# A four-layer decoder on 8 cores: scores in 32-row groups, a one-operation length mask, values by ScalarE, residual steps apart, no clock-keeping matmuls

## What was changed

- The scores of the heads of 8 go in four groups of 32 rows with four heads each. The keys are written four times (`k4`), two copies by GpSimd and two by ScalarE (before: four and four). A unit takes eight matmuls with 32 rows and 256 columns (before: four with 64 rows and 512 columns). The two units of a stream are one step: each has half of the columns of all four PSUM banks, and the step waits until both units of the stream before are read (this also at the sites with heads of 64). Each stream's key copies have their own place.
- The length mask of a stream is written by one VectorE operation of 128x512 (before: a 128x64 operation on VectorE and a 128x1024 one on GpSimd). Four mask matmuls with 512 columns serve a stream, two for each unit before, so the count stays.
- In layer 0 ScalarE copies the values from PSUM (before: VectorE), and the token mask is applied in the operation that adds the residual (before: in one of its own).
- The residual is a step of its own (`res`) behind the norm on GpSimd; where a bias follows the norm's own, the two are added once at the start, which saves one addition for each stream.
- All 92 `warm` matmuls are gone from the order, and the whole order of the steps is another one.

```diff
 HP = H // 2
-K8_LOW = HP // 2
+RG = 4
+HG = H // RG
+K4_LOW = 2
...
-q:0.1 k:0.1 zero_rows:3 q:0.2 lengths:0.1 scores:0.0 exp:0.0 input_turn:3 scores:0.1 k:0.2 scores:0.2 turn:0.0
...
+k:0.1 shift:0.0 v:0.0 q:0.1 input_turn:2 exp:0.0 input_turn:3 q:0.2 exp:0.1 shift:0.1 k:0.2 lengths:0.1
+lengths:0.2 scores:0.1 key_masks turn:0.0 k:0.3 rstd:0.0 v:0.1 turn:0.1 q:0.3 ctx_stats:0 norm:0.0 shift:0.2
...
-        k8 = sb("k8", [P, HP, 2 * SW])
+        keys = sb("keys", [P, 2 * HP * SW])
-        qW, kW = k8[:, :, 0:SW], k8[:, :, SW:2 * SW]
+        k4 = keys[:].rearrange("p (s j t) -> p s j t", s=NS, j=HG)
+        qW, kW = (keys[:, i * HP * SW:(i + 1) * HP * SW].rearrange("p (c t) -> p c t", t=SW) for i in range(2))
...
-        len_mask = attT[:].rearrange("p c t -> p (c t)").bitcast(BF16).rearrange("p (s w) -> p s w", s=2)
+        len_mask = attT[:].rearrange("p c t -> p (c t)").bitcast(BF16).rearrange("p (s w) -> p s w", s=NS)
...
                 engine.wait_ge(scores_done, n)
-        def k8_slot(s):
-            return slice(s % 2 * SW, (s % 2 + 1) * SW)
-        def wait_k8_slot(engine, a, s):
-            wait_scores(engine, NU * a if a == WIDE_SITES[-1] + 1 and s < 2 else NU * a + 2 * s - 2)
+        def wait_k4_slot(engine, a, s):
+            if a == WIDE_SITES[-1] + 1:
+                wait_scores(engine, NU * a)
+            elif a > 0:
+                wait_scores(engine, NU * (a - 1) + 2 * s + 2)
+        def sc_half(u):
+            return sc[:, :, u % 2 * HG * T:(u % 2 + 1) * HG * T]
         def shift_operands(u):
-            S4 = sc[:, 2 * (u % 2):2 * (u % 2) + 2, :].rearrange("p g (j k) -> p g j k", k=T)
-            top4 = top[:, u % 2, :].rearrange("p (g j o) -> p g j o", g=2, o=1).to_broadcast([P, 2, HP, T])
-            return S4, top4, probs[:, u % 2, :].rearrange("p (g j k) -> p g j k", g=2, k=T)
+            S4 = sc_half(u).rearrange("p g (j k) -> p g j k", k=T)
+            top4 = top[:, u % 2, :].rearrange("p (g j o) -> p g j o", g=RG, o=1).to_broadcast([P, RG, HG, T])
+            return S4, top4, probs[:, u % 2, :].rearrange("p (g j k) -> p g j k", g=RG, k=T)
...
                     elif kind == "scores":
-                        a, u = step[1:]
-                        n = NU * a + u
-                        s = u // 2
-                        if n >= 2:
-                            pe.wait_ge(scores_read, n - 1)
-                        banks = [sc[:, 2 * (u % 2) + g, :] for g in range(2)]
+                        a, s = step[1:]
+                        units = (2 * s, 2 * s + 1)
+                        if NU * a + 2 * s > 0:
+                            pe.wait_ge(scores_read, NU * a + 2 * s)
                         if SITES[a]["wide"]:
...
                         else:
-                            if u % 2 == 0:
-                                pe.wait_ge(k8_low_done, K8_N[(a, s)])
-                                pe.wait_ge(k8_high_done, K8_N[(a, s)])
-                                if SITES[a]["rope"]:
-                                    pe.wait_ge(rope_done, ROPE_N[("q", a, s)])
-                                else:
-                                    ring.wait_read(pe, ("q", a, s, "q"))
+                            pe.wait_ge(k4_low_done, K4_N[(a, s)])
+                            pe.wait_ge(k4_high_done, K4_N[(a, s)])
+                            if SITES[a]["rope"]:
+                                pe.wait_ge(rope_done, ROPE_N[("q", a, s)])
+                            else:
+                                ring.wait_read(pe, ("q", a, s, "q"))
                             masked = SITES[a]["lengths"] or SITES[a]["causal"]
                             if SITES[a]["lengths"]:
                                 pe.wait_ge(len_masked, LEN_N[(a, s)])
-                                pair = own_rows[:, 2 * (u % 2):2 * (u % 2) + 2, :].rearrange("p b t -> p (b t)")
-                                for g in range(2):
-                                    nc.tensor.matmul(banks[g], pair, len_mask[:, s % 2, g * 512:(g + 1) * 512],
+                                for g in range(RG):
+                                    nc.tensor.matmul(sc[:, g, :], quad_rows[:, g, :], len_mask[:, s, :],
                                                      start=True, stop=False, skip_group_check=True)
                             if SITES[a]["causal"]:
-                                for g in range(2):
-                                    nc.tensor.matmul(banks[g], ident_half[:], for_heads(causal[:], HP),
+                                for g in range(RG):
+                                    nc.tensor.matmul(sc[:, g, :], ident_half[:], for_heads(causal[:], 2 * HG),
                                                      start=not SITES[a]["lengths"], stop=False,
                                                      skip_group_check=True)
-                            for g in range(2):
-                                rows_ = slice(g * P // 2, (g + 1) * P // 2)
+                            for u in units:
                                 for b in range(2):
                                     tok = slice((2 * u + b) * T, (2 * u + b + 1) * T)
-                                    key = slice((2 * (u % 4) + b) * T, (2 * (u % 4) + b + 1) * T)
-                                    i = nc.tensor.matmul(banks[g][b * T:(b + 1) * T, :], qT[rows_, tok],
-                                                         k8[rows_, :, key], start=not masked, stop=True,
-                                                         skip_group_check=masked)
-                        i.then_inc(scores_done, 1)
+                                    key = slice((2 * (u % 2) + b) * T, (2 * (u % 2) + b + 1) * T)
+                                    for g in range(RG):
+                                        rows_ = slice(g * P // RG, (g + 1) * P // RG)
+                                        i = nc.tensor.matmul(sc_half(u)[b * T:(b + 1) * T, g, :], qT[rows_, tok],
+                                                             k4[rows_, s, :, key], start=not masked, stop=True,
+                                                             skip_group_check=masked)
+                        i.then_inc(scores_done, 2)
...
                 def mask_high_heads(a, s):
-                    wait_k8_slot(act, a, s)
-                    for c in range(K8_LOW, HP):
-                        i = nc.scalar.activation(k8[:, c, k8_slot(s)], kT[:, s * SW:(s + 1) * SW], ACT.Identity,
-                                                 scale=K("head_of_eight", c, 1), bias=K("zero"))
-                    i.then_inc(k8_high_done, 1)
+                    wait_k4_slot(act, a, s)
+                    for c in range(K4_LOW, HG):
+                        i = nc.scalar.activation(k4[:, s, c, :], kT[:, s * SW:(s + 1) * SW], ACT.Copy,
+                                                 scale=K("head_of_four", c, 1))
+                    i.then_inc(k4_high_done, 1)
...
                         mask_high_heads(a, s)
+                    elif kind == "v" and not SITES[step[1]]["bias"]:
+                        a, s = step[1:]
+                        if (a, s) == (0, 0):
+                            act.wait_ge(v8_zeroed, 1)
+                        m = NU * a + 2 * s - 3
+                        if m >= 0:
+                            ring.wait_filled(act, ("pv", m // NU, m % NU))
+                        bank = ring.wait_filled(act, step)
+                        w = D // 2
+                        for half in range(2):
+                            ps = slice(half * T, (half + 1) * T)
+                            records = slice(s % 2 * SB * HP, (s % 2 + 1) * SB * HP)
+                            src = bank[ps, 0:SB * w].rearrange("p (h d) -> p h d", d=DK)
+                            i = nc.scalar.activation(v8[ps, records, half * (DK + 1):half * (DK + 1) + DK], src, ACT.Copy)
+                        i.then_inc(ring.read(step), 1)
...
                         link(nc.vector.tensor_reduce(count[:], flags[:], X_AXIS, ALU.add))
-                        if LEN_N[(a, s)] > 1:
-                            dve.wait_ge(len_masked, LEN_N[(a, s)] - 1)
-                        nc.vector.tensor_scalar(late[:], K("iota"), count[:], -BIG, ALU.is_ge, ALU.mult)\
-                            .then_inc(counted, 1)
+                        if a > 0:
+                            wait_scores(dve, NU * (a - 1) + 2 * s + 2)
+                        nc.vector.scalar_tensor_tensor(
+                            len_mask[:, s, :].rearrange("p (x k) -> p x k", k=T),
+                            K("iota").rearrange("p (o k) -> p o k", o=1).to_broadcast([P, 2 * HG, T]), count[:],
+                            K("late_of").rearrange("p (x o) -> p x o", o=1).to_broadcast([P, 2 * HG, T]),
+                            ALU.is_ge, ALU.mult).then_inc(len_masked, 1)
...
                             link(nc.vector.reciprocal(den_u.rearrange("p (h o) -> p h o", o=1), o9[:, :, DK:DK + 1]))
```

(87 more changed lines are left out.)

205 lines of the change are left out of this document (108 added, 97 removed).

## The program it belongs to

```
Q = einsum('bsd,hdk->bhsk', x, Wq) * m      # 16 heads of 8
K = einsum('bsd,hdk->bhsk', kv, Wk) * m
V = einsum('bsd,hdk->bhsk', kv, Wv) * m
energy  = einsum('bhsk,bhtk->bhst', Q, K)
lengths = sum(energy[:, :, 0, :] != 0, axis=-1)       # per sequence and head
energy  = where(cols >= lengths, -inf, energy)         # layer 0 only
if causal: energy = where(cols[None] > cols[:, None], -inf, energy)
score = softmax(energy / sqrt(dk))
out = einsum('bhst,bhtk->bhsk', score, V) * m
x1 = layernorm(x + out)                                # layers 2 and 3: norm ahead, then x + out @ Wo + bo
```

## Where the time went without the edit

| | us |
|---|---|
| median of 3 runs (lowest 640.94, highest 683.33) | 641.53 |
| the profiled execution | 640.81 |
| its span, slowest core (fastest core 635.2) | 639.0 |
| TensorE busy (matmuls) | 603.1 (94%) |
| VectorE busy | 455.7 (71%) |
| ScalarE busy | 367.3 (57%) |
| GpSimd busy | 260.3 (41%) |
| scores of the heads of 8, largest and subtraction on VectorE | 77.8 and 78.4 |
| mean granted clock of TensorE, slowest core | 0.984 |

### One profiled run, no edit

How to read it: one execution, slowest core, us unless ns; L and a number is a source line. 1 busy time by engine, 2 the same in 40 slices (tenths; PEclk the granted TensorE clock), 3 DMA queues, 4 the chain that set the end, 5 groups by cost and what they waited for, 6 DMA issues and landing times.

```text
span 639.0 us, 17966 instructions; the slowest of 8 cores (635.2 to 639.0 us)
## 1 busy us (share of the span) xinstructions
PE 603.1 (94%) x7252; PEld 469.8 (74%) x7252; DVE 455.7 (71%) x1031; ACT 367.3 (57%) x698; POOL 260.3 (41%) x340
## 2 busy tenths in 40 slices
PE   5998889999999999999979999988999999999998
PEld 3455566688777787977955576775776788899997
DVE  4998789888897877789648899847899763422222
ACT  4746454455344345534435658788988876644542
POOL 3468557452302202024999766566457311000000
PEclk9999698999999999999989999999999999999999
DMA  9850000000000000000007000000000000000001
GB/s 237 280 166 2 2 1 2 2 2 3 2 3 2 3 2 2 2 4 1 3 5 259 2 3 2 2 2 0 3 2 2 3 1 1 2 0 1 2 1 34
DMA packets 6257, 16.72 MB, mean 26 GB/s; under 512 B 1560, under 2 KB 4896, under 8 KB 5536
## 3 DMA queue, kind: packets, MB, share of 16 engines
q1 hardware_dynamic: 6176, 15.57, 7.9%
HBM read 15.04 MB, written 0.52 MB: 24 GB/s over the span
## 4 chain that ended last, share of the span: by engine, by line
PE 65%; POOL 12%; DVE 10%; ACT 7%; issue 5%; DMA 1%; SPq 0%; DVEq 0%; POOLq 0%; ACTq 0%
PE work L905 9%; PE work L675 8%; PE work L894 8%; PE work L787 6%; PE work L848 5%; PE work L697 4%; POOL normed L1431 4%; PE work L818 4%; PE work L684 3%; PE sc L733 3%; PE work L804 3%; PE sc L765 2%; PE work L613 2%; PE work L834 2%; ACT L1036 2%
## 5 line engine op out<-in xcount | busy, mean ns | idle before, releaser
L1387 POOL TENSOR_SCALAR rstd<-stat 128x2 f32<-128x2 f32 x52 | 11.9, 228 | 216.5 <-DVE stat L1082 216.2
L993 ACT ACTIVATE pT<-work 128x512 f32<-128x512 f32 x128 | 69.2, 594 | 47.6 <-PE work L787 47.2
L984 ACT ACTIVATE probs<-probs 128x1024 f32<-128x1024 f32 x64 | 67.2, 1054 | 39.6 <-DVE probs L1221 39.5
L1217 DVE TENSOR_REDUCE top<-sc 128x16 f32<-128x1024 f32 x64 | 77.8, 1216 | 7.5 <-PE sc L765 6.1
L1036 ACT ACTIVATE hid_late<-work,col 128x256 f32<-128x256 f32 x144 | 60.1, 475 | 39.4 <-PE work L894 39.0
L1221 DVE TENSOR_TENSOR probs<-sc,top 128x1024 f32<-128x1024 f32 x64 | 78.4, 1224 | 2.2
L1370 DVE SCALAR_TENSOR_TENSOR raw<-work,gates,raw 128x128 f32<-128x128 f32 x64 | 22.5, 351 | 70.7 <-PE work L905 70.5
L787 PE MATMUL work<-const,probs 128*128 128x128 f32 x512 | 70.3, 283 | 2.6 <-ACT hid_late L1036 1.1
L787 PEld LDWEIGHTS work<-const,probs 128*128 128x128 f32 x512 | 58.7, 145 | 16.7 <-issue 10.6
L1431 POOL TENSOR_SCALAR normed<-raw,stat,rstd 128x128 f32<-128x128 f32 x88 | 69.8, 801 | 2.9
L905 PE MATMUL work<-w_sb,hid_late 128*128 128x128 f32 x512 | 61.5, 276 | 0.6 <-ACT hid_late L1036 0.6
(11 more groups left out here) (143 smaller groups left out, 1068.7 us busy)
## 6 DMA issues: line engine op xcount, KB each, us to landing
w_sb<-weights SPq DMA_DIRECT2D x1, 4608.0 KB, 18.9
w_sb<-weights SPq DMA_DIRECT2D x2, 2048.0 KB, 12.8
row<-rows SPq DMA_DIRECT2D x1, 1344.0 KB, 9.0
w_sb<-weights SPq DMA_DIRECT2D x1, 1280.0 KB, 23.6
w_sb<-weights SPq DMA_DIRECT2D x1, 516.0 KB, 24.2
res<-x SPq DMA_DIRECT2D x4, 128.0 KB, 5.2
c_tok<-ctx SPq DMA_DIRECT2D x1, 512.0 KB, 10.6
bv_wide<-wide_bias SPq DMA_DIRECT2D x2, 256.0 KB, 20.2
```

The lines of the kernel that those rows point to most:

```text
L984: nc.scalar.activation(probs[:, u % 2, :], probs[:, u % 2, :], ACT.Exp, scale=float(dk) ** -0.5).then_inc(exp_done, 1)
L993: nc.scalar.activation(pT[:, u % 2, 4 * half:4 * half + 4, :], bank, ACT.Copy)\
L1217: link(nc.vector.tensor_reduce(top[:, u % 2, :].rearrange("p (g j) -> p g j", g=2), S4, X_AXIS, ALU.max))
```

## A guess before measuring

The prediction took TensorE to bound the kernel, with slack only in the first layer. From 641.5 us it took 20 for score work and 6 for unread matmuls and layer 0, and added 4 back: 619.5 us, between 603 and 635.

## Measured

Change in run time: -3.2%.

| | before | after |
|---|---|---|
| median | 641.24 us (4 runs: 640.58, 640.94, 641.53, 683.33) | 620.74 us (4 runs, 618.48 to 622.19) |
| ratio, 95% interval | | 0.9681 (0.9642 to 0.9719) |
| the profiled execution, its span | 640.81, 639.0 us | 620.38, 618.6 us |
| spans of the other cores | 635.2 us and up | 611.7 us and up |
| TensorE busy | 603.1 us | 574.4 us |

The account below looks back on a forecast made before the run.

Parts of the forecast that it names:

- The size of the score work: Score matmuls of the heads of 8: 0.46 us a unit, with tails 27 us against 52.8, 26 us less TensorE work.
- Taking 20 of 26 us of it as path: TensorE's score matmuls: stretches are 90% or more TensorE-bound, so 20 us of the saved work shortens the kernel.
- Halved key copies relieve ScalarE and GpSimd, which shortens few waits: Key copies on ScalarE and GpSimd: halving them was said to shorten few waits; no us were booked.
- The unread matmuls: 92 TensorE matmuls whose results nobody reads, busy 13.6 us, said to have mostly filled waits.
- The 6 us booked for them and for layer 0 together: Gain from dropping unread matmuls and taking value copies (6.7 us) and masking (6.0 us) off VectorE, against a longer mask operation.
- The 4 us back: Loss from scores waiting until VectorE has read both units before, and from a possibly lower first-layer clock: 4 us.
- The 0.87 that the forecast read: Granted clock in a 40 us first-layer stretch, where TensorE was busy 35.6 us and said to have slack.
- The way to the other side: Score matmuls overlap no better and TensorE and VectorE wait at each stream: about 638 us; within 2% 0.22, slower 0.06.

## Review

### Why the time came out as predicted, and which steps did not hold

The forecast was 619.5 us (603 to 635) and 620.74 us was measured, against 641.24 before. The total held because errors in its terms offset each other; that it came within 1.3 us is luck.

**Main cause.** The gain is that of the 32-row groups as a whole, less score work on TensorE together with half the key copies on ScalarE and GpSimd, with an order of the steps that uses them. With the 64-row score matmuls and the full number of key copies both put back, the changed kernel took 653.24 us, 32.5 us more, which is more than the whole gain: the new order and the relief of layer 0 without the groups are slower than the kernel before. In the kernel before, with its old order, the halved score work alone gave at most about 1 us (641.00 us against 641.69, ratio 0.9994, 0.9984 to 1.0004), and with the halved copies as well about 9 us (633.10 us against 642.02 by the medians; the ratio's interval, 0.9832 to 0.9956, allows 3 to 11 us). In profiled executions that combination shortened the span from 639.0 to 629.2 us, 9.8 of the 20.4 us that the whole change takes off it. The other half, of which 6.8 us lie in layer 0, came only with the rest of the change: the new order, the paired scores it was made for, and the relief of VectorE and GpSimd in layer 0. These were not told apart.

**The size of the score work held.** The sum expected 32-row matmuls to run eight side by side, 0.46 us a unit and with tails 27 us in all. They took 0.62 us a unit and 29.7 us in all, against 52.8 before. With nothing but the rows set back to 64 they took 51.4 us.

**Taking 20 of 26 us of it as path was the step that failed.** The argument was that the stretches are 90% or more TensorE-bound. In the changed kernel 21.7 us more of score work cost 12.6 us, 0.58 of each us; in the kernel before 20.2 us less of busy TensorE time gained at most about 1 us. A busy share of 46.9 in 50 us does not mean that an engine sets the time: in the same stretch ScalarE was busy 44.9 us, and the chain of waits of the whole span went through GpSimd for 12%. All of them walk one fixed order, and the shortened engine waited for the others: it stood idle 55.7 us instead of 35.9. The Trainium skill ("Perfetto Trace Analysis", Identifying the Most-Contended Engine) says that matmul busy share is not a good measure of how close TensorE is to its roofline. No run here measures that distance; what they show is that the busy share did not tell what a cut was worth, since 3% less busy time left the total where it was.

**"Halved key copies relieve ScalarE and GpSimd, which shortens few waits" was wrong.** With the number of copies put back alone, the changed kernel took 634.37 us, 13.6 us more, about as much as the score matmuls put back alone (633.35 us). All cores show it: the mean of the eight rose from 614.7 to 627.9 us. TensorE's waits for GpSimd's key copies grew from 1.4 to 6.7 us, and the rest is spread over smaller waits. In the kernel before, the copies halved on top of the halved scores gave some 8 us where the scores alone gave at most 1; the copies alone were not tried there. The sum had no term for them.

**The unread matmuls** were said to fill mostly waits, and that held: the kernel before takes 641.33 us without them (ratio 1.0007, 0.9995 to 1.0018), and with them the changed kernel takes 625.04 us, 4.3 us more. The 6 us booked for them and for layer 0 together are then left to layer 0 alone: 6.8 us there are not explained by the groups. What part the values on ScalarE have in it was not measured. With the values, the token mask and the length mask of layer 0 put back the kernel took 656.86 us, but VectorE then stood still 24.5 us for values that the new order brings late, and TensorE waited 9.8 us for GpSimd's mask.

**The 4 us back** for the pairing of scores and for the clock: in the new order the score matmuls waited 0.9 us for VectorE. In the old order the pairing is costly: the changed operations took 680.96 us there, with 32.2 us of waits for VectorE, more than half of them at the heads of 64. The clock of the first layer did stay lower, as was feared: 0.91 to 0.95 on the eight cores, where it was 0.94 to 1.00. The 0.87 that the forecast read for a stretch of that layer was the slowest core's alone; the others had 0.91 to 1.00. The kernel before lost no time by that lower clock when only the unread matmuls were taken out (0.93 to 0.97 there). The cores, which had ended within 3.8 us of each other, now end within 6.9 us, and the time is that of the slowest; how much of this is the clock was not isolated.

**The way to the other side** named in the forecast, no better overlap and a stop at each stream, did not come: the matmuls overlapped 1.73 times as well, and there was no such stop.

So 20 us were booked to the score work alone, which by itself brought next to nothing in the old order. Score work and copies together brought 9 to 10 there, and the rest of the change on top of them, booked at 6 less 4 back, brought the other 10 to 11.

### What to carry to other kernels

When several engines are each busy 80 to 95% of a stretch and follow one fixed order, price a cut on one of them by a run in which that cut stands alone: here 20 us of TensorE work were worth at most 1 us until ScalarE and GpSimd were relieved too. Undoing a part in a kernel whose order was made for it shows that it is needed, not what it gained (the parts put back cost 12.6, 13.6 and 36.1 us of a 20.5 us gain), so such a run needs its counterpart, the part alone in the kernel before. Packing the small contractions into 32-row tiles took TensorE's score work here from 51.4 to 29.7 us, and it also halved the zero-padded copies, which had been worth no less.

### What the runs showed of the hardware that was not expected

- ScalarE's key copies got shorter per copy. Before, as Identity with a scale and a bias operand, 589 ns; after, as Copy with the scale alone, 501 ns, for the same 128x256. The first line is the kernel before, the second the changed one:

```profile
L916 ACT ACTIVATE k<-kT,const 128x256 f32<-128x256 f32 x96 | 49.8, 589 | 12.3 <-POOL kT L1462 11.8
```

```profile
L910 ACT ACTIVATE keys<-kT,const 128x256 f32<-128x256 f32 x48 | 21.8, 501 | 18.2 <-POOL kT L1459 17.7
```

- A short stop of TensorE can be followed by a stretch at a lower clock. In the changed kernel with the key copies doubled, the slowest core had a stop of 2.0 us at 183 us, for which the profile names no engine, in an otherwise full stretch. The clock granted right behind it was 0.57, near the lower of its two levels (1.2 of 2.4 GHz), and at 212 us, behind another stop of 2.0 us, it was 0.61. Four stretches of this core:

```profile
180.00:184.00 4.00, 2.03 (x109) 1.82 (x101) 0.71 (x3) 0.00 (x0) 0.00 (x0) 1.00 0.01 4
184.00:188.00 4.00, 4.00 (x22) 4.00 (x23) 3.09 (x5) 0.00 (x0) 0.00 (x0) 0.57 0.01 4
...
208.00:212.00 4.00, 2.01 (x123) 1.82 (x112) 1.23 (x4) 0.00 (x0) 0.00 (x0) 0.97 0.02 4
212.00:216.00 4.00, 4.00 (x79) 3.56 (x77) 3.08 (x5) 2.25 (x3) 0.00 (x0) 0.61 0.01 4
```

- In the same run core 0 had a stop of 1.4 us in that part, kept a clock of 1.00 in these stretches and was 5.9 us shorter through the heads of 64 (158.3 against 164.2 us).
- VectorE reads scores that lie across four PSUM banks, half a bank each, as fast as two whole banks: 1217 ns for the largest and 1224 ns for the subtraction, 1216 and 1224 ns before. Each is a mean over 64 operations, those of the heads of 64 too; so are the 77.8 and 78.4 us of the table before the change, where they stand as of the heads of 8 alone.
